# Conv, router and mixture-of-experts block on one core: the first stage rebuilt around 128-row correlations

## The chip, the cores and the metric

One core of a Trainium2 chip runs the whole kernel. The time is device microseconds of one execution; lower is better. The number that counts is the median of several executions. All work is float32 in and out; inside, many matrix products run on float32 operands or on pairs of float32r numbers ("high" and "low" parts).

## What is computed

The input `x` is 8 images of 192 channels by 16 x 16 pixels, so 2048 pixels, called tokens below. Cut to what matters:

```
x = x + conv(ln_c(x))                      # ln_c: normalise each pixel over its 192 channels
  conv(feature):
    feat_n = feature / |feature|           # unit length per pixel
    corr   = for 28 offsets (2 diagonals, a column and a row of a 7 x 7 window):
             dot(feat_n[pixel + offset], feat_n[pixel]), zero outside the image
    out    = [feature, corr] @ conv_w.T + conv_b          # 192 + 28 -> 192
t = tokens(x)
t = t + moe(ln_t(t))
  moe(xf): logits = xf @ Wg (8 experts); top 2; softmax of the two scores
    each expert takes its first 307 tokens of either choice (place by a running count)
    ye = (h[:, :512] * silu(h[:, 512:])) @ W2,  h = x @ W1 (192 -> 1024)
    out[token] += weight * ye
```

## The kernel before, in words

The kernel has a first stage (conv, router, dispatch) and a second one (eight experts, a Fori loop). Every engine has its own program, and semaphores tie them. In each engine's block at the end of its part the order of the calls is written out by hand; that order is what the change edits.

**First stage.** Tokens lie on the 128 partitions. The 2048 tokens are 16 tiles of 128; four tiles (two images) make a group, and there are four groups, g = 0 to 3. For each group:

- DVE `stats` (L649) takes mean and variance of each token, ACT `deviation` (L484) two roots, DVE `scales` (L659) small reciprocals, and ACT `features` (L490) writes the unit-length features `f`.
- PE `turn_f` (L905) transposes `f` into banks 0 and 1 (128 channels and the other 64). ACT `take_features` (L502) copies both to SBUF as `ft_a` (128 rows) and `ft_b` (64 rows), which have two buffers each and 51 zero columns at either end. For g >= 2 it waits for the conv of two groups before.
- PE `grams` (L914): for each tile, the products of its 128 pixels with a window of 230 pixels around them (WIN = 128 + 2 x 51), once over `ft_a` (L923) and once over `ft_b` (L924). ACT `take_gram` (L509) copies them out, two tiles at a time.
- SP `gram_round` (L336) writes this to DRAM with one row length and reads it back with another, so that the band around the diagonal becomes straight (`near`). POOL `correlations` (L408) picks the 28 offsets, masks them and scales them into `fc`. POOL `copy_f` (L402) has put the 64 last channels there; for g >= 2 it first waits for `turn_corr` of two groups before.
- PE `turn_corr` (L928) transposes `fc`, ACT `take_corr` (L517) copies it to `ct`, and PE `conv` (L939) makes 208 columns per tile (192 of the conv, 16 for the router): L947 with 128 rows, L948 with 93. The result lies in `both`, banks 5 and 6, for every group, so conv(g) waits until DVE has read conv(g-1).
- DVE then works through one group after another: `combine` (L684, router scores), `residual` (L691), `choose` (L710, top two), `stats_b` (L700), `find_slots` (L731), `row_scales` (L746), `spots` (L755). `find_slots` waits for PE `places` (L966, the running count over tokens), `places` for `choose`. PE `fill_table` (L985) adds the tokens of `spots` to a table of slots. After the last group DVE `indices` (L771) turns the table into lists for gather and scatter.
- ACT `deviation_b` (L521) and `normed` (L526) write the normalised token rows, POOL `double` (L429) copies a part of them once more, SP `store_rows` (L356) writes them to `rows_dram`, `store_x1` (L351) writes x to the output.

`router_sums` and `router_back` (L951, L957) make a combined router weight once; DVE `center` and `take_router` (L670, L678) take them. `keep_busy` (L898) issues dummy bf16 products of 512 columns; it stands in five places, with 14, 4, 6, 8 and 24 of them.

**Second stage.** POOL `gather` (L446) fetches the 5 x 128 rows of an expert by indirect DMAs; it waits for all `rows_out` and for `source_ready`. PE `turn_rows` (L1029) transposes the first three tiles, ACT `slots_hi` (L575) and DVE `slots_lo` (L810) split them, and the expert's products (L1059 to L1084) run. SP loads each expert's weights (1.4 MB, `load_weights`, L328), ACT and DVE split them. POOL adds the results to the output by indirect DMA (L474). When all is done, the block's end (L127 of the framework) drains each engine and has all engines meet.

Of the kernel before, what the change touches and what calls it, by code (L numbers as in the profile page):

```python
# [29 lines left out]
F32 = mybir.dt.float32  # L30
# [8 lines left out]
P = 128  # L39
# [11 lines left out]
SPAN = 2 * REACH + 1  # L51
WIN = P + 2 * REACH
# [69 lines left out]
def metaformer_kernel(nc, x, conv_wt, conv_w, wg, w1, w2, consts, out):  # L122
# [4 lines left out]
    with ExitStack() as ctx:  # L127
# [6 lines left out]
        bank = [ctx.enter_context(nc.psum_tensor(f"bank{i}", [P, 512], F32)) for i in range(5)]  # L134
# [3 lines left out]
        conv_out = both[:, :].rearrange("p (t n) -> p t n", t=TILES)  # L138
# [29 lines left out]
        ft_a = pair("ft_a", [P, GROUP + 2 * REACH])  # L168
        ft_b = pair("ft_b", [CB, GROUP + 2 * REACH])
# [58 lines left out]
        wt = [sb(f"wt{b}", [P, SLOT_TILES]) for b in range(2)]  # L228
        xh_a = sb("xh_a", [P, USED], F32R)
# [15 lines left out]
        fills = sem("fills"); before_ready = sem("before_ready"); passed = sem("passed"); v_step = sem("v_step")  # L245
# [21 lines left out]
        block = ctx.enter_context(nc.Block())  # L267
# [47 lines left out]
        def _(sp):  # L315
# [40 lines left out]
            def store_rows(g):  # L356
                sp.wait_ge(doubled, g + 1)
                sp.wait_ge(tn_ready, g + 1)
                sp.dma_start(rows_dram[g * GROUP:(g + 1) * GROUP, :].rearrange("(t p) r -> p t r", p=P),
                             row[g][:, :, :]).then_inc(rows_out, 16)  # L360
# [12 lines left out]
            store_rows(2)  # L373
            store_x1(3)
            store_rows(3)
# [13 lines left out]
        def _(pool):  # L389
# [10 lines left out]
            G.memset(conv_b[:, C + E:], 0.0).then_inc(fills, 1)  # L400

# [57 lines left out]
            pool.wait_ge(rows_out, 16 * GROUPS)  # L459
# [20 lines left out]
        def _(s):  # L480
# [28 lines left out]
            def take_gram(g):  # L509
                for h in range(2):  # L510
# [3 lines left out]
                    nc.scalar.copy(gram[g % 2][:, 2 * h:2 * h + 2, :],  # L514
                                   bank[2 + h][:, :].rearrange("p (t w) -> p t w", t=2)[:, :, 0:WIN]).then_inc(gram_sb, 1)
# [10 lines left out]
            def normed(g):  # L526

                s.wait_ge(shift_ready, g + 1)
                for n in range(g * TILES, (g + 1) * TILES):
                    last = nc.scalar.activation(row[g][:, n - g * TILES, ROW_X:ROW_B2], xt[:, n, :], ACT.Identity,  # L530
                                                bias=shift_b[:, n:n + 1], scale=rstd_b[:, n:n + 1])
                last.then_inc(tn_half, 1)
# [104 lines left out]
        def _(v):  # L637
# [484 lines left out]
```

## Time and profile before

| | us |
|---|---|
| median of 3 runs (274.39, 279.75, 280.27) | 279.75 |
| the profiled execution, its own time | 276.5 |
| its span in the trace | 274.7 |
| mean granted TensorE clock in it | 0.87 of full |

The profile shows for each engine when it was busy, what each instruction waited for, and the chain of work that ended last. PE is TensorE's matrix products, PEld its weight loads, DVE VectorE, ACT ScalarE, POOL GpSimd, SP SyncE; a q behind an engine is its queue. "x2" counts instructions: each float32 product here is two. Granted clock 1.00 is 2.4 GHz and 0.50 is 1.2 GHz.

| busy in the span | us |
|---|---|
| PE | 230.1 |
| DVE | 157.9 |
| ACT | 131.4 |
| POOL | 119.0 |

### The profile page before, as it was taken

The numbers are of one execution on the slowest core, as the hardware profiler recorded it, in microseconds if no ns is written. First come the engines' busy times: TensorE is split into PE (matmuls) and PEld (weight loads), VectorE is DVE, ScalarE is ACT, GpSimd is POOL, SyncE is SP. The second block draws the span as 40 slices with busy tenths as digits, with TensorE's granted clock in tenths as the row PEclk, the third lists the DMA queues.
The fourth block names the chain that finished last, engine by engine and source line by source line (L and its number), as shares of the span: only waits on it lengthen the run. The fifth ranks groups of instructions, "written<-read, shape, count | busy, mean of one in ns | idle before, by whom it ended". The sixth has DMA issues, their size and how long they took to land.

```text
span 274.7 us, 4475 instructions
## 1 busy us (share of the span) xinstructions
PE 230.1 (84%) x1336; PEld 198.4 (72%) x1336; DVE 157.9 (57%) x503; ACT 131.4 (48%) x324; POOL 119.0 (43%) x130
## 2 busy tenths in 40 slices
PE   7598988887485852999998999999989999999920
PEld 2346456646383421899998999989979999999910
DVE  3513004366929740299587687785875886975510
ACT  2533224252302720367575675765764866854510
POOL 1000101020200057135875876876847858146181
PEclk9755558999656896599999999999999999999985
DMA  6312120386952348203482772863944924215042
GB/s 213 109 34 66 34 65 2 84 207 207 284 166 77 121 99 266 52 9 87 84 237 58 138 202 53 195 150 46 249 95 63 237 76 43 26 17 55 1 43 27
DMA packets 25839, 29.39 MB, mean 107 GB/s; under 512 B 4739, under 2 KB 22368, under 8 KB 25824
## 3 DMA queue, kind: packets, MB, share of 16 engines
q1 hardware_dynamic: 18144, 20.16, 25.3%
q0 software_dynamic: 7680, 9.05, 19.9%
q8 instruction: 6, 0.10, 0.2%
q14 instruction: 9, 0.07, 0.1%
HBM read 19.86 MB, written 9.35 MB: 106 GB/s over the span
## 4 chain that ended last, share of the span: by engine, by line
PE 73%; issue 7%; ACT 6%; DVE 6%; DMA 3%; POOL 1%; POOLq 1%; SPq 0%; DVEq 0%; ACTq 0%
PE bank L1082 8%; PE bank L1067 7%; PE bank L1066 7%; PE bank L1063 6%; PE bank L1059 6%; PE bank L1060 6%; PE bank L923 5%; PE bank L924 5%; PE bank L1084 4%; PE both L947 3%; DMA xt<-x_tokens 3%; PE both L948 3%; PE bank L991 2%; PE both L1082 2%; PE both L1038 2%
## 5 line engine op out<-in xcount | busy, mean ns | idle before, releaser
L474 POOL DMA_INDIRECT out<-y,goal x40 | 64.5, 1613 | 41.2 <-DVE y L869 32.7
L453 POOL DMA_INDIRECT rows<-rows_dram,source x40 | 43.8, 1094 | 25.7 <-issue 11.6
L846 DVE TENSOR_TENSOR act<-bank,sil 128x308 f32<-128x308 f32 x64 | 30.6, 479 | 28.0 <-ACT sil L597 22.5
L597 ACT ACTIVATE sil<-bank 128x308 f32<-128x308 f32 x64 | 27.4, 428 | 34.4 <-PE bank L1067 29.8
L1059 PE MATMUL bank<-xh_a,hi_a 128*128 128x308 f32 x128 | 39.7, 310 | 0.7 <-ACT xh_a L580 0.7
L1066 PE MATMUL bank<-x_b,hi_b 128*128 128x308 f32 x128 | 39.8, 311 | 0.0
L1063 PE MATMUL bank<-xl_a,hi_a 128*128 128x308 f32 x128 | 39.7, 310 | 0.1
L1067 PE MATMUL bank<-x_b,lo_b 128*128 128x308 f32 x128 | 39.7, 310 | 0.0
L1060 PE MATMUL bank<-xh_a,lo_a 128*128 128x308 f32 x128 | 39.6, 309 | 0.0
L1082 PE MATMUL bank<-w,ah 128*128 128x384 f32 (+1 forms) x128 | 38.1, 362 | 0.0
L1084 PE MATMUL bank<-w,al 128*128 128x192 f32 (+1 forms) x128 | 32.1, 251 | 0.0
L838 DVE TENSOR_TENSOR al<-act,ah 128x308 fp32r<-128x308 f32 x64 | 30.1, 471 | 0.1
L590 ACT CAST ah<-act 128x308 fp32r<-128x308 f32 x64 | 28.4, 443 | 1.8 <-DVE act L846 1.4
L1059 PEld LDWEIGHTS bank<-xh_a,hi_a 128*128 128x128 f32 x128 | 24.6, 192 | 1.1 <-issue 1.0
L1066 PEld LDWEIGHTS bank<-x_b,hi_b 128*128 128x128 f32 x128 | 24.6, 192 | 0.6 <-issue 0.3
L1063 PEld LDWEIGHTS bank<-xl_a,hi_a 128*128 128x128 f32 x128 | 24.6, 192 | 0.4 <-DVE xl_a L816 0.3
L1060 PEld LDWEIGHTS bank<-xh_a,lo_a 128*128 128x128 f32 x128 | 24.6, 192 | 0.0
L1067 PEld LDWEIGHTS bank<-x_b,lo_b 128*128 128x128 f32 x128 | 24.5, 192 | 0.0
L1084 PEld LDWEIGHTS bank<-w,al 128*128 128x128 f32 (+1 forms) x128 | 23.8, 186 | 0.0
L1082 PEld LDWEIGHTS bank<-w,ah 128*128 128x128 f32 (+1 forms) x128 | 23.4, 183 | 0.2
L618 ACT ACTIVATE y_part<-bank,wt 128x192 f32<-128x192 f32 (+1 forms) x32 | 13.5, 423 | 17.2 <-PE bank L1084 12.9
L869 DVE SCALAR_TENSOR_TENSOR y<-bank,wt,y_part 128x192 f32<-128x192 f32 (+1 forms) x32 | 13.4, 418 | 13.3 <-ACT y_part L618 12.9
(134 smaller groups left out, 401.9 us busy)
## 6 DMA issues: line engine op xcount, KB each, us to landing
raw_b<-w SPq DMA_DIRECT2D x16, 256.0 KB
raw_a<-w SPq DMA_DIRECT2D x8, 512.0 KB
raw<-w SPq DMA_DIRECT2D x8, 384.0 KB
rows_dram<-row SPq DMA_DIRECT2D x4, 514.0 KB, 5.2
gram_dram<-gram SPq DMA_DIRECT2D x8, 230.0 KB, 2.7
out<-xt SPq DMA_DIRECT2D x4, 384.0 KB, 4.5
xt<-x_tokens SPq DMA_DIRECT2D x1, 1152.0 KB, 8.4
near<-gram_dram SPq DMA_DIRECT2D x8, 103.0 KB, 2.2
```

Of the source, the lines that this page charges most:

```text
L453: G.indirect_dma_start(out=rows[b][:, t, :], out_offset=None, in_=rows_dram, in_offset=bass.IndirectOffsetOnAxis(ap=source[:, n:n + 1], ax ...
L474: nc.gpsimd.indirect_dma_start(out=out, out_offset=bass.IndirectOffsetOnAxis(ap=goal[0:m, n:n + 1], axis=0), in_=y[0:m, t, :], in_offset=N ...
L590: nc.scalar.copy(ah[:, j, lo:hi], act[n % 3][:, 0:hi - lo]).then_inc(a_hi, 1)
L838: V.tensor_tensor(al[:, j, lo:hi], act[n % 3][:, 0:hi - lo], ah[:, j, lo:hi].bitcast(F32), ALU.subtract).then_inc(a_lo, 1)
L846: V.tensor_tensor(act[n % 3][:, 0:hi - lo], bank[2 * (n % 2)][:, 0:hi - lo], sil[n % 2][:, 0:hi - lo], ALU.mult).then_inc(act_ready, 1)
L1059: T.matmul(o, hi_a[b][:, cols], xh_a[:, lo:hi], start=True, stop=False)
L1060: T.matmul(o, lo_a[b][:, cols], xh_a[:, lo:hi], start=False, stop=False)
L1063: T.matmul(o, hi_a[b][:, cols], xl_a[:, lo:hi], start=False, stop=False)
L1066: T.matmul(o, hi_b[b][:, cols], x_b[:, lo:hi], start=False, stop=False)
L1067: mm = T.matmul(o, lo_b[b][:, cols], x_b[:, lo:hi], start=False, stop=True)
L1082: T.matmul(acc, ah[:, j, cols], w_2[b][:, j, :, :].rearrange("p h n -> p (h n)"), start=(j == 0), stop=(j == NH - 1))
L1084: mm = T.matmul(acc[:, 0:C], al[:, j, cols], w_2[b][:, j, 0, :], start=False, stop=(j == NH - 1), skip_group_check=True)
```

## The change

- `ft_b` has 128 partitions, of which the lower 64 hold channels and the upper 64 zeros, written once by POOL. `ft_a` and `ft_b` have four buffers, one for each group, without zero columns; two of `ft_b` lie in a buffer of gathered rows that is not yet in use.
- A tile's window in `grams` is 179 columns (SEEN = 128 + 51) within its image, in place of 230; POOL zeroes the edges of `gram` once, and the copy goes to the columns between.
- ACT copies only `ft_a`; DVE copies `ft_b` (`take_tail`).
- The conv of odd groups goes to banks 2 and 3 (`low`), that of even ones to banks 5 and 6, so conv(g) waits for the residual of g-2. conv(1) waits for all copies of grams.
- The order on PE, ACT, DVE and SP is another. DVE chooses before it makes the residual in every group; `normed` tells POOL, and POOL tells SP, in halves; the last group's rows are stored in two transfers.
- The dummy products are 20 at the start and 40 at the end of the stage, and none between (14, 4, 6, 8, 24 before).
- SP waits for all gathers of expert 1 before it loads expert 2's weights. The block is opened with `no_gpsimd_drain=True`.

```diff
+SEEN = P + REACH
-        bank = [... f"bank{i}" ... for i in range(5)]
+        bank = [... f"bank{i}" ... for i in range(2)]
+        low = ctx.enter_context(nc.psum_tensor("low", [P, 1024], F32))
+        bank += [low[:, 0:512], low[:, 512:1024]]
...
-        conv_out = both[:, :].rearrange("p (t n) -> p t n", t=TILES)
+        conv_out = [o[:, :].rearrange("p (t n) -> p t n", t=TILES) for o in (both, low)]
-        ft_a = pair("ft_a", [P, GROUP + 2 * REACH])
-        ft_b = pair("ft_b", [CB, GROUP + 2 * REACH])
+        ft_a = [sb(f"ft_a{g}", [P, GROUP])[:, :] for g in range(GROUPS)]
+        ft_b = [sb(f"ft_b{g}", [P, GROUP])[:, :] for g in range(2)]
+        ft_b += [rows[0][:, :, :].rearrange("p t r -> p (t r)")[:, h * GROUP:(h + 1) * GROUP] for h in range(2)]
-        block = ctx.enter_context(nc.Block())
+        block = ctx.enter_context(nc.Block(no_gpsimd_drain=True))
 # SP, store_rows: halves for the last group; the order
-            AHEAD = 3
-            for g in range(AHEAD):
+            for g in range(GROUPS):
                 gram_round(g)
             load_weights(0, 0)
             store_x1(0)
-            gram_round(AHEAD)
+            store_rows(0)
+            load_weights(1, 1)
             store_x1(1)
-            load_weights(1, 1)
-            store_rows(0)
+            store_rows(1)
             store_x1(2)
-            store_rows(1)
             store_rows(2)
+            store_rows(3)
             store_x1(3)
-            store_rows(3)
+            sp.wait_ge(rows_in[1][1], 16 * (SLOT_TILES - FRONT_TILES))
 # POOL
-            for b in range(2):
-                for ft in (ft_a, ft_b):
-                    G.memset(ft[b][:, 0:REACH], 0.0)
-                    G.memset(ft[b][:, REACH + GROUP:], 0.0)
...
             G.memset(conv_b[:, C + E:], 0.0).then_inc(fills, 1)
+            for g in range(GROUPS):
+                G.memset(ft_b[g], 0.0).then_inc(blank, 1)
+            for b in range(2):
...
+                    G.memset(edges[:, at:at + REACH], 0.0)
+                    G.memset(edges[:, at + REACH + 2 * SEEN:at + 2 * WIN], 0.0).then_inc(blank, 1)
             def double(g):
-                pool.wait_ge(tn_half, g + 1)
-                G.tensor_copy(row[g][:, :, ROW_B2:], row[g][:, :, ROW_B:ROW_B2]).then_inc(doubled, 1)
+                for h in range(2):
+                    t = slice(2 * h, 2 * h + 2)
+                    pool.wait_ge(tn_half, 2 * g + h + 1)
+                    G.tensor_copy(row[g][:, t, ROW_B2:], row[g][:, t, ROW_B:ROW_B2]).then_inc(doubled, 1)
 # ACT
             def take_features(g):
                 s.wait_ge(f_turned, g + 1)
-                if g >= 2:
-                    s.wait_ge(conv_done, g - 1)
-                nc.scalar.copy(ft_a[g % 2][:, REACH:REACH + GROUP], bank[0][:, :])
-                nc.scalar.copy(ft_b[g % 2][:, REACH:REACH + GROUP], bank[1][0:CB, :]).then_inc(ft_ready, 1)
+                nc.scalar.copy(ft_a[g], bank[0][:, :]).then_inc(ft_ready, 1)
             deviation(0)
             features(0)
+            take_features(0)
             deviation(1)
-            take_features(0)
             features(1)
             take_gram(0)
+            take_features(1)
             deviation(2)
-            take_features(1)
             features(2)
             take_gram(1)
-            take_corr(0)
+            take_features(2)
             deviation(3)
-            take_features(2)
             features(3)
             take_gram(2)
+            take_corr(0)
+            take_features(3)
+            take_gram(3)
             take_corr(1)
-            take_features(3)
             deviation_b(0)
+            take_corr(2)
             normed(0)
-            take_gram(3)
-            take_corr(2)
             deviation_b(1)
+            take_corr(3)
             normed(1)
-            take_corr(3)
 # DVE
+            def take_tail(g):
+                v.wait_ge(blank, g + 1)
+                v.wait_ge(f_turned, g + 1)
+                V.tensor_copy(ft_b[g][0:CB, :], bank[1][0:CB, :]).then_inc(ft_half, 1)
+            take_tail(0)
             for g in (1, 2, 3):
                 stats(g)
                 scales(g)
                 if g == 1:
                     center()
+                take_tail(g)
                 if g == 2:
                     take_router()
             for g in range(GROUPS):
                 combine(g)
+                choose(g)
+                residual(g)
+                stats_b(g)
                 if g + 1 < GROUPS:
-                    residual(g)
-                    choose(g)
+                    find_slots(g)
+                    row_scales(g)
                 else:
-                    choose(g)
-                    residual(g)
-                stats_b(g)
-                find_slots(g)
-                row_scales(g)
+                    row_scales(g)
+                    find_slots(g)
                 spots(g)
 # PE
-            BUSY_START, BUSY_FIRST, BUSY, BUSY_BEFORE, BUSY_END = 14, 4, 6, 8, 24
+            BUSY_START, BUSY_END = 20, 40
             def grams(g):
                 pe.wait_ge(ft_ready, g + 1)
+                pe.wait_ge(ft_half, g + 1)
...
-                    own = slice(REACH + t * P, REACH + (t + 1) * P)
-                    win = slice(t * P, t * P + WIN)
+                    own = slice(t * P, (t + 1) * P)
+                    start = t // 2 * PIXELS + t % 2 * (P - REACH)
+                    win = slice(start, start + SEEN)
                     T.matmul(o, fa[:, own], fa[:, win], start=True, stop=False)
                     last = T.matmul(o, fb[:, own], fb[:, win], start=False, stop=True)
             def conv(g):
                 if g == 0:
                     pe.wait_ge(conv_in, 32)
-                else:
-                    pe.wait_ge(x1_ready, g)
+                if g == 1:
+                    pe.wait_ge(gram_sb, 2 * GROUPS)
+                if g >= 2:
+                    pe.wait_ge(x1_ready, g - 1)
             turn_f(0)
             router_sums()
             grams(0)
-            router_back()
             turn_f(1)
             grams(1)
+            router_back()
             turn_f(2)
-            keep_busy(BUSY_FIRST, bank[7])
+            grams(2)
             turn_corr(0)
             conv(0)
-            grams(2)
+            turn_f(3)
+            grams(3)
             turn_corr(1)
             conv(1)
             places(0)
-            turn_f(3)
-            grams(3)
-            fill_table(0)
             turn_corr(2)
             conv(2)
+            fill_table(0)
             places(1)
-            fill_table(1)
             turn_corr(3)
             conv(3)
+            fill_table(1)
             places(2)
             fill_table(2)
-            keep_busy(BUSY, bank[0])
             places(3)
-            keep_busy(BUSY_BEFORE, bank[0])
             fill_table(3)
             keep_busy(BUSY_END, bank[0])
```

## Rows read from the trace of the kernel before

**Rows 1.** The page, granted TensorE clock in 40 equal slices of the span, in tenths
```profile
PEclk9755558999656896599999999999999999999985
```

**Rows 2.** Windows: length, then busy us (x instructions) by engine, granted clock, DMA share, GB/s
```profile
17.00:21.00 4.00, 4.00 (x9) 1.87 (x8) 0.00 (x0) 0.54 (x1) 0.00 (x0) 0.50 0.19 59
...
40.50:43.80 3.30, 3.30 (x10) 3.21 (x11) 1.07 (x6) 0.11 (x2) 1.35 (x6) 0.50 0.03 5
...
110.40:115.60 5.20, 5.18 (x19) 4.87 (x20) 1.50 (x3) 1.19 (x3) 1.00 (x1) 0.50 0.21 56
```

**Rows 3.** Groups by line, first 115 us: busy, mean ns of one, idle before
```profile
L924 PE MATMUL bank<-ft_b 64*128 64x230 f32 x32 | 14.3, 537 | 0.0
...
L948 PE MATMUL both<-conv_b,ct 93*128 93x208 f32 x32 | 10.6, 419 | 0.0
```

**Rows 4.** Chain that ended last, in order of time: start, us, what
```profile
14.32 1.06 PE bank L924 x2
...
47.06 0.58 PE bank L924 x2
...
53.11 0.35 PE both L948 x2
...
76.55 0.69 PE both L948 x2
```

**Rows 5.** Timeline of DVE: start, us, instruction, count, idle before
```profile
4.17 1.14 DVE L653 BATCH_NORM_STATS2 stat_a<-xt 128x6 f32<-128x192 f32 x4 [4.17 <-DMA xt<-x_tokens]
...
60.59 0.18 DVE L687 TENSOR_TENSOR part<-both,sd_a 128x32 f32<-128x32 f32 x1
...
65.23 0.38 DVE L707 BATCH_NORM_AGGREGATE mv_b<-stat_b 128x2 f32<-128x6 f32 x4
68.02 0.22 DVE L735 TENSOR_TENSOR place_e<-bank,onehot 128x64 f32<-128x64 f32 x1 [2.41 <-PE bank L982]
...
71.34 0.49 DVE L766 TENSOR_TENSOR tile_e<-onehot,kept_e 128x320 fp32r<-128x320 bf16 x1
```

**Rows 6.** Timeline of ACT
```profile
7.41 1.86 ACT L498 ACTIVATE f<-xt,shift_a,q_a 128x192 f32<-128x192 f32 x4 [1.25 <-DVE shift_a L667]
...
21.80 0.54 ACT L514 COPY gram<-bank 128x460 f32<-128x460 f32 x1 [3.71 <-PE bank L924]
...
26.04 0.58 ACT L507 COPY ft_b<-bank 64x512 f32<-64x512 f32 x1
```

**Rows 7.** Timeline of PE
```profile
11.07 0.59 PE L954 MATMUL bank<-wg_a,ones_f 128*128 128x8 f32 x2
...
23.55 0.48 PE L910 MATMUL bank<-cst,f 128*128 128x128 f32 x1
...
25.10 0.42 PE L911 MATMUL bank<-cst,f 128*64 128x128 f32 x1
...
85.31 1.90 PE L991 MATMUL bank<-tile_e,lane_e 128*128 128x40 f32 x8 [3.73 <-DVE tile_e L766]
...
94.64 5.35 PE L902 MATMUL bank<-ones 128*128 128x512 bf16 x24
```

**Rows 8.** Timeline of POOL
```profile
27.45 0.89 POOL L416 TENSOR_TENSOR picked<-near,cst 128x28 f32<-128x28 f32 x4 [11.69 <-DMA near<-gram_dram]
...
93.36 0.58 POOL L431 COPY row<-row 128x256 f32<-128x256 f32 x1 [7.83 <-ACT row L530]
98.50 1.25 POOL L453 DMA_INDIRECT rows<-rows_dram,source  x1 [4.57 <-DMA rows_dram<-row]
```

**Rows 9.** Waits, 100 to 125 us: who waited for whom, total us, times, longest
```profile
PE both L1038 <- DMA rows<-rows_dram,source: 8.2, 1, 8.2
```

**Rows 10.** Timeline of the SP queue
```profile
99.29 0.50 SPq L331 DMA_DIRECT2D raw_b<-w  x1
```

**Rows 11.** Instructions of one line: count, ns min/median/max, first and last start
```profile
L385 SPq EVENT_SEMAPHORE  x1: 17/17/17, 271.2 to 271.2; - x1
...
L127 POOLq DRAIN  x1: 9658/9658/9658, 264.8 to 264.8; - x1
...
L127 SPq DRAIN  x1: 13/13/13, 271.8 to 271.8; - x1
```

More of the change, by code:

```diff
@@ L132, in sem @@
             return ctx.enter_context(nc.semaphore(name))
-        bank = [ctx.enter_context(nc.psum_tensor(f"bank{i}", [P, 512], F32)) for i in range(5)]
+        bank = [ctx.enter_context(nc.psum_tensor(f"bank{i}", [P, 512], F32)) for i in range(2)]
+        low = ctx.enter_context(nc.psum_tensor("low", [P, 1024], F32))
+        bank += [low[:, 0:512], low[:, 512:1024]]
+        bank.append(ctx.enter_context(nc.psum_tensor("bank4", [P, 512], F32)))
         both = ctx.enter_context(nc.psum_tensor("both", [P, 1024], F32))
@@ L400, in _ @@
             G.memset(conv_b[:, C + E:], 0.0).then_inc(fills, 1)
+            for g in range(GROUPS):
+                G.memset(ft_b[g], 0.0).then_inc(blank, 1)
+            for b in range(2):
+                edges = gram[b][:, :, :].rearrange("p t w -> p (t w)")
+                for h in range(2):
+                    at = 2 * h * WIN
+                    G.memset(edges[:, at:at + REACH], 0.0)
+                    G.memset(edges[:, at + REACH + 2 * SEEN:at + 2 * WIN], 0.0).then_inc(blank, 1)
             def copy_f(g):
@@ L429, in double @@
             def double(g):
-                pool.wait_ge(tn_half, g + 1)
-                G.tensor_copy(row[g][:, :, ROW_B2:], row[g][:, :, ROW_B:ROW_B2]).then_inc(doubled, 1)
+                for h in range(2):
+                    t = slice(2 * h, 2 * h + 2)
+                    pool.wait_ge(tn_half, 2 * g + h + 1)
+                    G.tensor_copy(row[g][:, t, ROW_B2:], row[g][:, t, ROW_B:ROW_B2]).then_inc(doubled, 1)
             copy_f(0)
@@ L458, in _ @@
             pool.wait_ge(source_ready, 1)
-            pool.wait_ge(rows_out, 16 * GROUPS)
+            pool.wait_ge(rows_out, 16 * (GROUPS + 1))
             gather(0)
@@ L513, in take_gram @@
                     s.wait_ge(gram_done, 2 * g + h + 1)
-                    nc.scalar.copy(gram[g % 2][:, 2 * h:2 * h + 2, :],
-                                   bank[2 + h][:, :].rearrange("p (t w) -> p t w", t=2)[:, :, 0:WIN]).then_inc(gram_sb, 1)
+                    at = 2 * h * WIN + REACH
+                    nc.scalar.copy(to[:, at:at + 2 * SEEN].rearrange("p (t w) -> p t w", t=2),
+                                   bank[2 + h][:, :].rearrange("p (t w) -> p t w", t=2)[:, :, 0:SEEN]).then_inc(gram_sb, 1)
             def take_corr(g):
@@ L529, in normed @@
                 for n in range(g * TILES, (g + 1) * TILES):
-                    last = nc.scalar.activation(row[g][:, n - g * TILES, ROW_X:ROW_B2], xt[:, n, :], ACT.Identity,
+                    done = nc.scalar.activation(row[g][:, n - g * TILES, ROW_X:ROW_B2], xt[:, n, :], ACT.Identity,
                                                 bias=shift_b[:, n:n + 1], scale=rstd_b[:, n:n + 1])
-                last.then_inc(tn_half, 1)
+                    if n % 2:
+                        done.then_inc(tn_half, 1)
             def split_hi(half, b, which):
@@ L686, in combine @@
                 v.wait_ge(conv_done, g + 1)
-                then(V.tensor_tensor(part[:, :, :], conv_out[:, :, C + E:NW],
+                then(V.tensor_tensor(part[:, :, :], conv_out[g % 2][:, :, C + E:NW],
                                      sd_a[:, tiles(g)].unsqueeze(2).broadcast_to([P, TILES, E]), ALU.mult))
-                then(V.tensor_tensor(score[:, :, :], conv_out[:, :, C:C + E], part[:, :, :], ALU.add))
+                then(V.tensor_tensor(score[:, :, :], conv_out[g % 2][:, :, C:C + E], part[:, :, :], ALU.add))
             def residual(g):
@@ L694, in residual @@
                     n = g * TILES + t
-                    last = V.scalar_tensor_tensor(out=xt[:, n, :], in0=conv_out[:, t, 0:C],
+                    last = V.scalar_tensor_tensor(out=xt[:, n, :], in0=conv_out[g % 2][:, t, 0:C],
                                                   scalar=norm[:, n:n + 1], in1=xt[:, n, :],
@@ L907, in turn_f @@
                     pe.wait_ge(ft_ready, g)
+                    pe.wait_ge(ft_half, g)
                 pe.wait_ge(f_ready, g + 1)
```

23 lines of the change are left out of this document (15 added, 8 removed).

## The prediction, made before the changed kernel was timed

> **What bounds the kernel now.** I read the page first. The granted clock by slices [rows 1] is at its lower level (5) from the third to the sixth slice (14 to 41 us), lowered again around the twelfth and the seventeenth (75 to 89 and 103 to 117 us), and full behind that: the experts run at full clock from about 116 us, and nothing in the change touches their work. So the question is when they start and what lies behind them. They start at 110.4 us, at half clock until 115.6 [rows 2]. Ahead of that PE waits 8.2 us for gathered rows [rows 9]; ahead of the gathers POOL waits 4.6 us for the last stored rows [rows 8].
>
> The chain of waits in order of time shows that up to 81 us the stage is PE's: products of `grams` and `conv` one after another, with copies of ACT of 0.6 us between [rows 4, 6]. DVE's timeline shows the other side. A group costs it 60.59 to 65.61 (combine to `stats_b`) and 68.02 to 71.83 (`find_slots` to `spots`), 5.02 + 3.81 = 8.83 us, with 2.4 us of waiting for PE between [rows 5]. Four such groups are 35.3 us. Whatever happens on PE, this is the floor of the back part.
>
> **Grams.** One product (two instructions) of 230 columns takes 1.06 us at half clock and 0.58 at full [rows 4]. The conv's of 208 columns takes 0.69 and 0.35 [rows 4], and 4 x 208 columns at 1.2 and 2.4 GHz are just 0.69 and 0.35. By that count 230 columns should take 0.77 and 0.38; grams pay 0.29 and 0.20 on top. The two differ in the rows of the second product: 64 in grams, 93 in conv [rows 3]. In the windows PEld is busy under half of the grams' stretch and nearly all of the conv's [rows 2], so in grams weight loads wait for the product ahead. I take it that the change from a 128-row to a 64-row product is what costs this, and that 128-row products of zeros lose it. Then a product of 179 columns takes 4 x 179 columns: 0.60 at half, 0.30 at full, and a round of 8 takes 4.8 or 2.4 us, where it took 8.5 or 4.7. If the extra stays, 0.60 + 0.29 = 0.89, and a round takes 7.1 or 4.0. I take the former, as the 93-row product is the nearest row; the latter is a rival below.
>
> TensorEngine Tiling, section Key Properties, in the Trainium skill says that changing the tiling mode, not just the tile, drains TensorE. By that rule the 64-row product would drain the array twice per tile, and the sum is the one taken; without it, it is the rival's. The trace agrees as far as 64-row pairs pay 0.29 us and 93-row pairs nothing.
>
> **The front part, new.** Start as now: features(0) ready at 9.27 us [rows 6]. Then each round must pass through transposes (2.0 us at half clock, 23.55 to 25.52 [rows 7]; 1.1 at full by the same columns), DVE's new copy of 64 x 512, and the chain stats, deviation, scales, features, which is 7.41 + 1.86 - 4.17 = 5.1 us [rows 5, 6]. The DVE copy is shown nowhere. ACT's is 0.58 [rows 6]; I take 0.6, and bound it by 0.3 and 1.2; it is in the path three times, so -1 to +2 us. A round is 6.8 to 7.7 us, I take 7.25. PE's own round is transposes, copy, grams: 4.1 to 7.4 us, so it is hidden behind that chain. `router_back` (1.9 us at half clock, before 23.55 [rows 7]) and `take_router` cost 0.6 between them. features(3) are then ready at 9.27 + 3 x 7.25 + 0.6 = 31.6. `router_sums` cannot start before 11.07 [rows 7], its loads' landing, and doesn't lengthen the round. ACT then copies grams(2) (2 x 0.48) and `ct` (0.6): conv(0) at 33.3. PE has waited there, so I price it at half clock, 8 x 0.69 = 5.5, with the clock rising toward its end (it had risen after the conv of 40.5 to 43.8, [rows 2] and [rows 1]): to 38.0. turn_f(3) 1.1, copy 0.6, and combine(0) begins at 39.8.
>
> What hides the rest: POOL's memsets of `ft_b` and edges (about 3 us by the sizes) lie ahead of 9.3 us, when POOL's first work comes. The corr round trip starts with the second copy of a round (21.80 + 0.54) and ends at 27.45, 5.1 us [rows 6, 8], plus 1.5 on POOL; corr(0) is there by about 25, its user turn_corr(0) at 28. copy_f(2), queued on POOL ahead of correlations(1), waits for that turn_corr, still some 10 us ahead of need. Four `ft` buffers and the second conv output take away waits that would otherwise stand there; they are priced in the order above, and nothing else is gained.
>
> **The back part, new.** DVE is then the bound. Group 0 waits for places(0), which on PE comes after grams(3) and conv(1). From turn_f(3)'s end: copy 0.6, grams 2.4, turn_corr 0.6, copy 0.6, conv 2.8, places 0.2 at full clock, 7.3 us with the handovers. DVE needs 0.6 + 5.0 = 5.7: a stall of 1.7. At half clock it is 0.6 + 4.8 + 1.1 + 0.6 + 5.5 + 0.3 = 12.9, a stall of 7.2. I take 1.7, as the clock has just risen. In groups 1 to 3 places comes in time even at half clock: per group PE has turn_corr, copy, conv, fill_table, places = 9.4 us with its slack of one group, against 8.83 on DVE. The last group loses `seen` (0.45) and gains a wait for the root of ACT (0.45), since row_scales is first. spots(3) ends at 39.8 + 35.3 + 1.7 = 76.8. PE idles there, so fill_table(3) is at half: 1.9 + 0.2 [rows 7], 78.9. `indices` 0.7: 79.6. The rows of normed(3) are ready earlier (about 76), their store takes 98.50 - 93.94 = 4.6 us before POOL starts [rows 8], perhaps 4 for the second half: 80. First gather at 80.5.
>
> **The experts' start.** The third gather now starts 2.9 us after the first and lands by 108.2 with the weights of expert 2 beside it (issued at 99.3 [rows 10]), 6.8 us later. New: starts 83.4, lands 86.4 to 90.2, wherever the new wait of SP puts it. But PE has 40 dummy products in its queue ahead of `turn_rows`. 24 took 5.35 us at full clock, 0.22 each [rows 7]; at half 0.43. They start at 78.9 after idling. The experts ran 5.2 us at half before the clock rose [rows 2], so I take 5.1 us at half (12) and 28 at full (6.2): 90.2. The dummies, not the gathers, end last; so SP's wait is worth 0 here, up to 3.8 if the dummies were gone. Its own cost: expert 2's weights are issued at about 95, not 80, land by 101 to 103, and are first touched after expert 0, near 108. First expert product: 90.2 + 0.95 (transposes at full) + 0.65 (copy) = 91.8, at full clock.
>
> Before, it was 110.4 at half until 115.6. The same 20 products of 308 columns at full take 2.8 us, so the equal start is 112.8. Gain 21.0 us.
>
> **The end.** SP has its last wait over at 271.2 and its drain at 271.8, while POOL's drain runs from 264.8 for 9.66 us, to 274.5 [rows 11]. Without it the engines meet at about 272.0: 2.7 us. Bounds 0 and 2.8.
>
> **Sum.** 276.5 - 21.0 - 2.7 = 252.8 us, against the profiled execution's own time. That one is 3.25 us below the median of the three shown, which spread over 6; I add nothing for it, but it opens the range upward.
>
> **Rivals.**
> - *A, half clock through the front and conv(1).* For: grams held half clock from 14 to 41 us [rows 1]. Against: where products came without gaps, as in the conv at 40.5, it was full by their end, and the new grams have none inside a round. Price: combine(0) at 43.2 (7.7 per round, conv 5.5, turn 2.0), stall 7.2: 3.4 + 5.5 = 8.9 later, 261.7.
> - *B, the extra of grams stays (it belongs to their columns, or to both operands from one buffer).* Rounds of PE at half are 2.0 + 0.6 + 7.1 = 9.7, over the chain. combine(0) at 49.0, stall 3.1: 10.6 later, 263.4.
> - *C, the clock is kept full right from the 20 dummies.* Three rounds at 6.8 and a conv(0) at 2.8 put combine(0) 3.3 earlier, fill_table takes 1.1 less, so the dummies start at 74.5 and take 8.9: experts from 85.1, 6.7 earlier, 246.1, with the gathers just in time. Against: PE idles 3 us and more in every round.
> - *D, slower than before: expert 2's weights run late, and all after it.* SP's queue holds every later load behind the wait for expert 1's gathers. If loads ran one expert late, each of seven experts would wait for 1.4 MB, 6 us and more: 42 us against the gain of 23.7, 294 us or so. It decides once the load lands after 108. Against: 5 us or more of slack at expert 2, and later loads keep their present place behind the splits.
> - *E, `no_gpsimd_drain` removes no time.* 255.5.
>
> **Chances.** The forecast 0.60 (248 to 258 of its own, with E in it), A 0.17, B 0.08, C 0.08, D 0.02, other mishaps 0.05. The range 246 to 263 takes in A and C. A measurement tells about 2% apart from no change, 5.6 us, so all but D and the worst mishaps are faster: faster 0.94, same 0.03, slower 0.03.
>
> **What would show it.** Right: L924 as 128*128 with 179 columns, and product pairs 0.60 or 0.30 us apart; combine of group 0 near 40; DVE without waits from then but one of some 2 us at L735's line; dummies ending near 90 and no wait for gathers; no long POOL drain. Wrong: pairs near 0.9; DVE waiting for places in each group; PE waiting for gathered rows or for w_lo in experts 1 and 2.

## The result and the profile after

| | before | after |
|---|---|---|
| median of 10 runs | 278.86 us (274.39 to 280.27) | 249.81 us (248.43 to 250.92) |
| the same without slower executions | 276.60 us (4 runs) | 249.81 us (all 10) |
| profiled execution | 276.5 us | 249.5 us, span 247.7 us |

Some executions of a kernel come out over 1.5% slower than its fastest one, at a lower granted clock; apart from the first row of the table and executions named singly, all ratios and times below leave them out.

The ratio is 0.9033, with a 95% interval of 0.8988 to 0.9078; by the medians it is 26.8 us. The forecast was 252.8 us in a range of 246 to 263. The time lies inside, 3 us below the forecast. So the comparison to make is of places, not of the sum.

The page first: the span, and the granted clock in 40 slices of 6.2 us. Where [rows 1] have the lower level from the third to the sixth slice, there are now only single lowered slices between full ones. The lower level comes back with conv(3), which runs at half clock from 53.5 to 58.8 us, and stands at 62 to 80 us, where PE has little to do.

```profile
span 247.7 us, 4499 instructions
PEclk9979799976555999999999999999999999999995
```

One window (columns as in [rows 2]), within the grams of group 0:

```profile
13.30:15.20 1.90, 1.90 (x8) 1.90 (x8) 1.09 (x8) 0.74 (x2) 0.00 (x0) 0.50 0.00 0
```

It is at half clock. PE's timeline gives the price of a product, at L952 first at half clock (13.33) and then at full (37.29):

```profile
13.33 0.81 PE L952 MATMUL low<-ft_a 128*128 128x179 f32 x2
13.93 0.80 PE L953 MATMUL low<-ft_b 128*128 128x179 f32 x2
...
31.78 0.59 PE L978 MATMUL both<-conv_a,ft_a 128*128 128x208 f32 x2 [1.58 <-ACT ct L536]
...
37.29 0.47 PE L952 MATMUL low<-ft_a 128*128 128x179 f32 x2
37.59 0.47 PE L953 MATMUL low<-rows 128*128 128x179 f32 x2
...
73.66 1.90 PE L1022 MATMUL bank<-tile_e,lane_e 128*128 128x40 f32 x8 [6.66 <-DVE tile_e L790]
75.39 11.12 PE L928 MATMUL bank<-ones 128*128 128x512 bf16 x40
86.34 0.27 PE L1066 MATMUL both<-cst,rows 128*128 128x128 f32 x1
87.82 0.38 PE L1087 MATMUL bank<-xh_a,hi_a 128*128 128x308 f32 x1 [0.66 <-ACT xh_a L598]
```

From start to start a product takes 0.60 us at half clock and 0.30 at full, where it took 1.06 and 0.58 [rows 4]. conv(0) begins after 1.58 us of waiting and yet at full clock, and has ended by 34.7, when the next transposes start. The 40 dummies run from 75.39 to 86.5, and `turn_rows` follows with no wait. DVE's timeline, beside [rows 5]:

```profile
10.64 0.68 DVE L692 COPY ft_b<-bank 64x512 f32<-64x512 f32 x1 [3.06 <-PE bank L938]
...
17.63 0.68 DVE L692 COPY ft_b<-bank 64x512 f32<-64x512 f32 x1 [3.07 <-PE bank L938]
...
36.43 0.17 DVE L711 TENSOR_TENSOR part<-both,sd_a 128x32 f32<-128x32 f32 x1
...
43.71 0.23 DVE L759 TENSOR_TENSOR place_e<-bank,onehot 128x64 f32<-128x64 f32 x1 [2.13 <-PE bank L1013]
...
47.36 0.18 DVE L711 TENSOR_TENSOR part<-low,sd_a 128x32 f32<-128x32 f32 x1
...
56.05 0.18 DVE L711 TENSOR_TENSOR part<-both,sd_a 128x32 f32<-128x32 f32 x1
```

A round of the front part is 17.63 - 10.64 = 7.0 us, DVE's new copy 0.68. The back part begins at 36.43 with one wait for PE, 2.13 us in group 0; a group is 56.05 - 47.36 = 8.69 us with no wait. POOL's timeline, beside [rows 8], has the first gather 21.4 us sooner (77.06 against 98.50):

```profile
77.06 1.73 POOL L469 DMA_INDIRECT rows<-rows_dram,source  x1 [4.04 <-DVE goal L805]
```

At the end of the program, the instructions of two lines on SP's queue (count, ns, first and last start) replace the long drain of [rows 11]:

```profile
L395 SPq EVENT_SEMAPHORE  x1: 17/17/17, 247.1 to 247.1; - x1
...
L128 SPq EVENT_SEMAPHORE  x2: 17/17/17, 247.5 to 247.6; - x2
```

The engines meet 0.5 us after SP's last wait, where it was 3.5 us. The last expert product starts 24.0 us sooner (238.27 against 262.29), and 24.0 + 3.0 is the 27.0 us between the two profiled executions.

### The profile page after: what moved, and what is told of

Read it like the earlier page. It is cut to its first block, busy times and chain, and to the rows that moved or that the text cites. A ratio compares the mean times of both kernels' runs of the same rounds, so it can differ in the third digit from the quotient of the medians.

```text
span 247.7 us, 4499 instructions
## 1 busy us (share of the span) xinstructions
PE 208.2 (84%) x1340; PEld 191.7 (77%) x1340; DVE 160.7 (65%) x507; ACT 128.3 (52%) x320; POOL 123.8 (50%) x138
## 4 chain that ended last, share of the span: by engine, by line
PE 57%; DVE 20%; issue 10%; ACT 9%; POOL 2%; DMA 1%; DVEq 0%; ACTq 0%; POOLq 0%
PE low L1110 5%; PE bank L1110 4%; PE bank L1094 3%; PE bank L1091 3%; PE bank L1087 3%; PE low L1095 3%; PE bank L1095 3%; PE low L1094 3%; PE bank L1088 3%; PE low L1091 3%; PE low L1088 3%; PE low L1087 3%; ACT f L514 3%; PE low L1112 2%; PE bank L1112 2%
## 5 line engine op out<-in xcount | busy, mean ns | idle before, releaser
L1087 PE MATMUL bank<-xh_a,hi_a 128*128 128x308 f32 x64 | 19.9, 311 | 0.7 <-ACT xh_a L598 0.7
L1094 PE MATMUL bank<-x_b,hi_b 128*128 128x308 f32 x64 | 19.7, 308 | 0.2 <-issue 0.2
L1091 PE MATMUL bank<-xl_a,hi_a 128*128 128x308 f32 x64 | 19.7, 308 | 0.1
L1095 PE MATMUL bank<-x_b,lo_b 128*128 128x308 f32 x64 | 19.6, 306 | 0.0
L1095 PE MATMUL low<-x_b,lo_b 128*128 128x308 f32 x64 | 19.6, 306 | 0.0
L1094 PE MATMUL low<-x_b,hi_b 128*128 128x308 f32 x64 | 19.6, 306 | 0.0
L1088 PE MATMUL low<-xh_a,lo_a 128*128 128x308 f32 x64 | 19.5, 304 | 0.0
L1110 PE MATMUL low<-w,ah 128*128 128x384 f32 x64 | 19.5, 368 | 0.0
L1091 PE MATMUL low<-xl_a,hi_a 128*128 128x308 f32 x64 | 19.4, 304 | 0.0
L1088 PE MATMUL bank<-xh_a,lo_a 128*128 128x308 f32 x64 | 19.4, 303 | 0.0
```

The lines of the kernel that those rows point to most:

```text
L1087: T.matmul(o, hi_a[b][:, cols], xh_a[:, lo:hi], start=True, stop=False)
L1088: T.matmul(o, lo_a[b][:, cols], xh_a[:, lo:hi], start=False, stop=False)
L1091: T.matmul(o, hi_a[b][:, cols], xl_a[:, lo:hi], start=False, stop=False)
L1094: T.matmul(o, hi_b[b][:, cols], x_b[:, lo:hi], start=False, stop=False)
L1095: mm = T.matmul(o, lo_b[b][:, cols], x_b[:, lo:hi], start=False, stop=True)
L1110: T.matmul(acc, ah[:, j, cols], w_2[b][:, j, :, :].rearrange("p h n -> p (h n)"), start=(j == 0), stop=(j == NH - 1))
```

## The experiments

Three groups of runs, each on one chip, with the kernel before beside them. That one took 273.5, 273.7 and 273.2 us in them, and 276.6 in the runs of the result, so kernels are best compared within a group; a difference across groups is uncertain by some 3 us. The theory: of the 1.06 us of a gram product 0.29 was the change between 128-row and 64-row products (0.20 of 0.58 at full clock); with it gone the front part is held by the chain of features, the back part by DVE, and the experts begin when the dummies end. The chief rivals: the 64 rows are no cost, or cost by themselves; the order of work gave the gain; the gathers set the start.

### First group of runs (kernel before: 273.5 us)

**a_64rows**: the new kernel with the second product of a gram back on 64 rows.

```diff
-                fa, fb = ft_a[g], ft_b[g]
+                fa, fb = ft_a[g], ft_b[g][0:CB, :]
```

> The changed kernel with one thing undone: the second product of grams takes 64 rows again (the lower half of the same buffer). Theory (a change between 128-row and 64-row products costs the extra): a pair of products 0.60 + 0.29 = 0.89 us apart at half clock and 0.30 + 0.20 = 0.50 at full, a round of 8 in 7.1 or 4.0 us. A front round is then PE's, some 9.7 us at half clock in place of 7.0, and the clock stays low longer; 256 to 262 us against 249.8. Rival (the extra belonged to the 230 columns or to the place of the windows): pairs stay at 0.60 and 0.30, 249.8 us within noise.

Measured: 263.76 us (260.98 to 264.61), ratio 0.9618 (0.9536 to 0.97). That is 14 us above the 249.81 of the result, or 16 by the ratios to the kernel before (0.9618 against 0.9033), and 1.8 above the top of what was expected. All four executions have a mean granted clock of 0.873 to 0.882, where the new kernel has 0.912 to 0.929. It is also 9.8 us below the kernel before: that is what all the rest of the change is worth without the 128 rows. PE's timeline:

```profile
22.13 0.96 PE L953 MATMUL low<-ft_b 64*128 64x179 f32 x2
23.02 0.97 PE L952 MATMUL low<-ft_a 128*128 128x179 f32 x2
...
48.23 0.57 PE L952 MATMUL low<-ft_a 128*128 128x179 f32 x2
48.73 0.57 PE L953 MATMUL low<-rows 64*128 64x179 f32 x2
```

From start to start 0.89 us at half and 0.50 at full, the predicted extra of 0.29 and 0.20. The expectation said that the clock would stay low longer, without a price for it: it is half from 13.9 to 44.6 us, where the new kernel's slices read 7, 9, 7, 9, 9, 9.

**b_128rows**: the kernel before, order and 230 columns as they were, with `ft_b` of 128 partitions and zeros in the upper 64 (POOL clears the buffers at the start; ACT's first copy of features and PE's first grams wait for that).

```diff
-        ft_b = pair("ft_b", [CB, GROUP + 2 * REACH])
+        ft_b = pair("ft_b", [P, GROUP + 2 * REACH])
...
+            for b in range(2):
+                G.memset(ft_b[b][:, :], 0.0).then_inc(blank, 1)
...
-                nc.scalar.copy(ft_b[g % 2][:, REACH:REACH + GROUP], bank[1][0:CB, :]).then_inc(ft_ready, 1)
+                nc.scalar.copy(ft_b[g % 2][0:CB, REACH:REACH + GROUP], bank[1][0:CB, :]).then_inc(ft_ready, 1)
```

> The kernel before with one thing done: ft_b has 128 rows, the lower half channels and the rest zeros, windows of 230 columns and the old order. Theory: pairs 0.77 us apart at half clock (1.06 before) and 0.39 at full (0.58), a round of 8 in 6.1 or 3.1 us (8.5 or 4.7). Grams are on the chain of waits there, so 2.4 us in each of the two rounds at half clock and 1.6 in the two at full, 8 us, and more if the clock rises sooner in unbroken products: 265 to 271 us against 278.9. Rival (the extra belongs to 230 columns or to both operands from one buffer): 278 to 280 us.

Measured: 258.77 us (258.13 to 261.49), ratio 0.9459 (0.9353 to 0.9565). Alone, in the old order, this part is worth 14.8 us, where the expectation priced 8 and left room for an earlier rise of the clock. PE's timeline and two windows:

```profile
15.49 0.97 PE L929 MATMUL bank<-ft_a 128*128 128x230 f32 x2
16.26 0.97 PE L930 MATMUL bank<-ft_b 128*128 128x230 f32 x2
...
23.06 0.55 PE L929 MATMUL bank<-ft_a 128*128 128x230 f32 x2
23.45 0.55 PE L930 MATMUL bank<-ft_b 128*128 128x230 f32 x2
```

```profile
13.80:17.60 3.80, 3.80 (x10) 3.38 (x11) 1.75 (x12) 2.19 (x5) 0.40 (x1) 0.50 0.00 0
18.10:24.00 5.90, 4.75 (x30) 4.35 (x30) 2.58 (x16) 3.65 (x9) 0.00 (x0) 1.00 0.41 110
```

0.77 and 0.39 us from start to start: 4 x 230 columns at the two levels, nothing on top. And after 3.8 us of such products the clock is full (it rose at 17.7), where the kernel before held half until 43.9. That was not for want of work. One window of the kernel before, from its first gram through `router_back` to the next transposes:

```profile
13.20:25.30 12.10, 12.10 (x32) 7.15 (x32) 4.17 (x27) 3.23 (x8) 0.40 (x1) 0.50 0.18 48
```

PE was busy for all of these 12.1 us, at half clock. The mean granted clock is 0.898 to 0.921 in the four executions with 128 rows and at most 0.883 in the 17 of the kernel before beside them. So the products are shorter, and with them the clock is up sooner; if the first is worth the 8 us that were priced for it, the second is worth some 7 (an estimate), which the expectation had named but not priced.

**b_nodrain** and **a_drain**: `no_gpsimd_drain` put into the kernel before, and taken out of the new one.

```diff
-        block = ctx.enter_context(nc.Block())
+        block = ctx.enter_context(nc.Block(no_gpsimd_drain=True))
```

> The kernel before with no_gpsimd_drain=True alone. Theory: the end follows SP's last wait by 0.5 us in place of 3.5, so 2.7 to 3.0 us less, 276 against 278.9. Rival (the time before the end is needed by something else, as the transfers' completion): no change.

Measured: 271.59 us (270.9 to 272.46), ratio 0.9944 (0.987 to 1.0018). That is 1.9 us less, and inconclusive by its time alone, as the interval takes in 1. In its trace the end follows SP's last wait by 0.9 us (268.2 to 269.1), where it was 3.5.

> The changed kernel with POOL's drain back. Theory: 2.7 to 3.0 us more than 249.8, 252.7. Rival: no change, and then the 0.5 us between SP's last wait and the end in the changed kernel has another reason.

Measured: 253.02 us (251.69 to 254.01), 3.2 over the new kernel's 249.81, which is from the runs of the result; by the ratios to the kernel before (0.9205 against 0.9033) it is 4.7. Instructions of the line that ends the program:

```profile
L128 POOLq DRAIN  x1: 9818/9818/9818, 242.0 to 242.0; - x1
...
L128 SPq EVENT_SEMAPHORE  x1: 17/17/17, 252.0 to 252.0; - x1
```

POOL's drain lasts to 251.8 and the end follows it, 3.2 us behind SP's own drain (248.8). The traces say 3 us and the times 3.2 to 4.7; rival E falls.

### Second group of runs (kernel before: 273.7 us)

**a_64grouped**: 64 rows again, but the four 128-row products of a round first and then the four 64-row ones, so that a round has two changes and not eight. It begins the sums of a bank in another order, so the correlations, and the routing that depends on them, are other than the reference's.

```diff
-                fa, fb = ft_a[g], ft_b[g]
...
+                fa, fb = ft_a[g], ft_b[g][0:CB, :]
+                for part in range(2):
+                    for t in range(TILES):
...
+                        ft = (fa, fb)[part]
+                        last = T.matmul(o, ft[:, own], ft[:, win], start=(part == 0), stop=(part == 1), skip_group_check=True)
```

> The changed kernel with 64-row second products, but in another order: in each round the four 128-row products first, then the four 64-row ones, so the row count changes twice a round and not eight times. The sums are the same. Theory (the change of row count costs): the products stand 0.60 (half clock) or 0.30 us (full) apart, but for one extra of 0.2 to 0.3 a round or two; 249.5 to 252 us. Rival (a 64-row product costs it by itself): the second half of each round at 0.89 or 0.50 apart, and between 249.8 and the 263.8 us of the kernel with 64 rows in turn, some 257.

Measured: 249.82, 254.82, 255.42 and 257.21 us, with mean granted clocks of 0.922, 0.898, 0.880 and 0.883. There is no ratio for it; the trace is of the last. PE's timeline, then a window:

```profile
20.83 2.72 PE L954 MATMUL low<-ft_a 128*128 128x179 f32 x8 [0.89 <-ACT ft_a L520]
23.48 2.75 PE L954 MATMUL low<-ft_b 64*128 64x179 f32 x8
26.17 0.59 PE L994 MATMUL bank<-conv_a,back_a 128*128 128x8 f32 x2
...
44.98 1.45 PE L954 MATMUL low<-ft_a 128*128 128x179 f32 x8 [0.89 <-ACT ft_a L520]
46.36 1.48 PE L954 MATMUL low<-rows 64*128 64x179 f32 x8
```

```profile
20.90:26.10 5.20, 5.20 (x16) 4.48 (x16) 2.27 (x14) 2.60 (x7) 1.37 (x6) 0.50 0.21 41
```

Four 128-row products with one change at their end take 23.48 - 20.83 = 2.65 us at half, which is 4 x 0.597 + 0.27, and 46.36 - 44.98 = 1.38 at full, 4 x 0.303 + 0.17. Some 0.08 us of each is the first product after a wait, which the new kernel pays too. The four 64-row ones with the change back take 26.17 - 23.48 = 2.69 us at half, 0.30 over four products. So a product of 64 rows costs no more than one of 128; each change of row count does. TensorEngine Tiling, section Key Properties, in the Trainium skill says that changing the tiling mode drains TensorE; the trace agrees, at some 0.2 to 0.3 us a change here at half clock.

The fastest execution took what was expected, 249.5 to 252, at the new kernel's mean clock. In the traced one, 7.4 us longer, PE was busy for the whole of 20.9 to 26.1, and in the same way of 30.9 to 36.2, and the clock stayed half (until 42.2). So in this order the clock came up late in some executions and not in others. The kernel before, b_128rows and a_64rows show together that 64-row products in turn with 128-row ones keep the clock down, and that gaps are not the reason. Whether the changes do it or the 64 rows themselves, a_64grouped does not settle.

**a_early**: the new kernel without SP's wait for expert 1's gathers, so that the later weights start early.

```diff
-            sp.wait_ge(rows_in[1][1], 16 * (SLOT_TILES - FRONT_TILES))
```

> The changed kernel without SP's wait for expert 1's gathers, so expert 2's weights are loaded beside the first gathers. Theory (the 40 dummy products end last, at 86.3 us, while the third gather has landed at about 83.5): the third gather lands up to 3.6 us later, 87.1 at most, so 0 to 0.8 us: 249.8 to 250.6. Rival (the gathers decide): 3 us or more, 253.

Measured: 248.84 us (247.56 to 249.86), ratio 0.9091 (0.9045 to 0.9138): not to be told from the unedited kernel (249.81 in the result's runs, 247.95 in the third group). PE's timeline:

```profile
77.44 11.59 PE L927 MATMUL bank<-ones 128*128 128x512 bf16 x40
88.87 0.27 PE L1065 MATMUL both<-cst,rows 128*128 128x128 f32 x1
```

The third gather started at 82.60. `turn_rows` follows the dummies at 88.87 with no wait, so the rows had landed before. SP's wait is worth nothing while 40 dummies stand there.

**a_end0** and **a_end20**: 40 dummies made none and 20 (the line of a_end20; a_end0 has 0).

```diff
-            BUSY_START, BUSY_END = 20, 40
+            BUSY_START, BUSY_END = 20, 20
```

> The changed kernel with no dummy products at the end of the stage. Theory: PE turns the rows when the third gather lands, 83.6 us, at half clock, so the first product comes at 85.8 and some 5 us at half clock cost 2.4: as good as a start at 88.2 where it was 87.8. 250.2 us, within 1 of the changed kernel. Rival (the dummies stand in the way, and the clock matters little, as ACT and DVE bound the first products anyway): 247.5.

> The changed kernel with 20 dummy products at the end in place of 40. Theory: they start at 75.4, 11 of them at half clock and 9 at full, and end at 82; the third gather lands at 83.6, PE still at full clock: 2.7 us less than with 40, 247.1. Rival (the clock falls again in the gap, or rises later with fewer dummies, as it does in some executions): 249 to 250.5 with a wide spread.

Measured: 250.08 us (248.81 to 250.54) with none and 247.68 us (246.3 to 248.98) with 20. `turn_rows` in PE's timeline, of a_end0 and then, behind its dummies, of a_end20:

```profile
85.50 0.48 PE L1066 MATMUL both<-cst,rows 128*128 128x128 f32 x1 [8.00 <-DMA rows<-rows_dram,source]
```

```profile
77.69 7.04 PE L928 MATMUL bank<-ones 128*128 128x512 bf16 x20
...
85.97 0.33 PE L1066 MATMUL both<-cst,rows 128*128 128x128 f32 x1 [1.25 <-DMA rows<-rows_dram,source]
```

Without dummies the rows can be turned at 85.50, but PE has waited 8 us and works at half clock until 92.8; with 20 the wait is 1.25 us. 40 cover the wait and run past it. The two times lie 2.4 us apart, and a_early, with 40 but without SP's wait, between them.

### Third group of runs (kernel before: 273.2 us)

**a_same**: the new kernel, unedited, so that this group has its own measure.

> The changed kernel again, unedited, as the measure for the three beside it on this chip. 249.8 us, within 1.

Measured: 247.95 us (245.84 to 248.52), ratio 0.906 (0.8995 to 0.9124).

**a_oneconv**: both convolution outputs in one bank, and conv(g) waits for residual(g - 1).

```diff
-        conv_out = [o[:, :].rearrange("p (t n) -> p t n", t=TILES) for o in (both, low)]
+        conv_out = [o[:, :].rearrange("p (t n) -> p t n", t=TILES) for o in (both, both)]
...
-                if g >= 2:
-                    pe.wait_ge(x1_ready, g - 1)
+                if g >= 1:
+                    pe.wait_ge(x1_ready, g)
```

> The changed kernel with every conv result in banks 5 and 6 again, so conv(g) waits for the residual of g-1. Theory (the second output keeps PE ahead of DVE in the back part): conv(1) is not held up, as residual(0) ends at 40.0 and it starts at 40.5; but conv(2) must wait for residual(1) at 51.0 in place of 44.9, and places(1) stands behind it on PE, which find_slots(1) wants at 52.4. 2.8 us of conv at full clock or 5.5 at half and fill_table make a stall of 3 to 7 us in groups 1 and 2 each: 256 to 264 us. Rival (DVE bounds the back part whatever PE does): 249.8.

Measured: 258.98 us (258.68 to 259.58), ratio 0.9492 (0.9455 to 0.9529): 11.0 us on top of a_same (10.5 between the two profiled executions). DVE's timeline, then one line of PE's:

```profile
57.64 0.22 DVE L759 TENSOR_TENSOR place_e<-bank,onehot 128x64 f32<-128x64 f32 x1 [5.11 <-PE bank L1013]
```

```profile
51.00 1.06 PE L978 MATMUL both<-conv_a,ft_a 128*128 128x208 f32 x2 [6.82 <-DVE xt L719]
```

PE and DVE now wait for each other: PE 6.8 us for DVE's residual, then DVE 5.11 us for PE's places, and in the next group (71.43) the same again with 4.98: together 10.1 us. The second output is what lets DVE run without waits in groups 1 to 3.

**a_places**: places(0) ahead of conv(1) instead of behind it.

```diff
-            conv(1)
             places(0)
+            conv(1)
```

> The changed kernel with places(0) ahead of conv(1) on PE and nothing else. Theory: it has all that it needs at 38.2 us and fits into PE's wait for ct (0.76 us); find_slots(0) no longer waits 2.1 us, and as DVE bounds the back part, all of it is kept: 247.7. Rival (PE or the gathers take the 2 us back later): 249.8.

Measured: 246.47 us (245.87 to 247.1), ratio 0.9031 (0.8993 to 0.9068): 1.5 below a_same. The intervals of the two ratios overlap, but the trace shows DVE's one wait gone:

```profile
41.74 0.19 DVE L759 TENSOR_TENSOR place_e<-bank,onehot 128x64 f32<-128x64 f32 x1
```

**a_best**: the same, with 22 dummies for 40.

> Both: places(0) ahead of conv(1), and 22 dummy products at the end in place of 40. Theory: the two gains add, 2.1 + 2.1 us: 245.6 us, below both kernels. Rival: they don't add, as the gathers' landing is the bound behind the dummies: 247.5.

Measured: 245.51 us (244.22 to 247.38), ratio 0.8989 (0.8935 to 0.9042). It has the lowest median of all, 2.4 us below the changed kernel in the same group. The two gains add only in part:

```profile
74.84 6.31 PE L928 MATMUL bank<-ones 128*128 128x512 bf16 x22
82.99 0.33 PE L1066 MATMUL both<-cst,rows 128*128 128x128 f32 x1 [1.84 <-DMA rows<-rows_dram,source]
...
84.52 0.60 PE L1087 MATMUL bank<-xh_a,hi_a 128*128 128x308 f32 x1 [0.66 <-ACT xh_a L598]
```

The dummies end at 81.15 and the rows come 1.84 us later, and the experts start at half clock (0.60 for a product that takes 0.38 at full). In this execution the second half of conv(0) ran at half clock too, so that combine(0) began at 38.10, where it was 36.66 in a_same. The time is 1.0 us below a_places, a difference that these runs don't tell from none.

## Why the prediction came out as it did

**Grams: right, for the stated reason.** Pairs at 0.60 and 0.30 us as forecast, and with 64 rows 0.89 and 0.50. Rival B, with its 263.4, falls as a forecast. As a price it was good: a_64rows took 263.76, with combine(0) at 47.1 and a stall of 3.7 where B has 49.0 and 3.1.

**The front part's rounds: right in the profiled execution.** 7.0, 7.0 and 7.15 us against 7.25 (6.8 to 7.7); the copy 0.68 against 0.6. features(3) ended at 30.46 against 31.6.

**The term that missed: "I price it at half clock", conv(0).** It ran at full: 31.78 to 34.68, 2.9 us where 4.7 were taken. That is 1.8 us of the 3.4 by which combine(0) came early (36.43 against 39.8); the rounds gave 1.1 and a shorter handover 0.4. The step took [rows 1] of the old grams as the clock's level for the new ones. But the old grams had held it down themselves: b_128rows, with nothing else changed, had it full from 17.7 us. Rival C had the full clock in the front part, but wanted it without a break, and put the end at 246.1; the new kernel is at half clock in most of grams(0) and of grams(2), and again from conv(3) on. Rival A falls altogether: in none of the nine traces of this front part does combine(0) come as late as its 43.2.

**How much of this is one execution's luck.** Nine traces have this order in the front part, and combine(0) begins between 36.43 us in the profiled execution of the result, the earliest, and 38.71 (a_end20). In a_drain and a_best the clock fell within conv(0), after PE had waited 3.25 us ahead of it, and "half clock" was right for half of it. From PE's timeline of a_drain:

```profile
32.45 0.52 PE L978 MATMUL both<-conv_a,ft_a 128*128 128x208 f32 x2
...
34.02 0.90 PE L979 MATMUL both<-conv_b,ct 93*128 93x208 f32 x2
```

In a_early, a_end0 and a_end20 conv(0) was at full clock, but all of grams(0) had run at half. The copies of grams then held up the next round, which took 8.2 to 8.6 us. The prediction called PE's round "hidden behind that chain"; at half clock it was not. From ACT's timeline of a_early:

```profile
14.32 1.86 ACT L513 ACTIVATE f<-xt,shift_a,q_a 128x192 f32<-128x192 f32 x4 [1.25 <-DVE shift_a L684]
...
17.73 0.46 ACT L530 COPY gram<-low 128x358 f32<-128x358 f32 x1 [1.20 <-PE low L952]
...
22.83 1.86 ACT L513 ACTIVATE f<-xt,shift_a,q_a 128x192 f32<-128x192 f32 x4 [1.25 <-DVE shift_a L684]
```

So the front part of this kernel is a range of some 2 us and not one number.

**The back part: right, slightly mis-sized.** DVE is the bound, 8.69 a group against 8.83, one stall of 2.13 against 1.7 for the cause named; a_places removes it and takes 1.5 us less. a_oneconv shows that the rest hangs on the second output, which the prediction priced only as "taking away waits": 11.0 us.

**The experts' start: right as to what sets it.** The dummies end last, SP's wait is worth nothing, fill_table takes 1.90 at half, 40 dummies 11.1 against 11.3. The first product came at 87.82 against 91.8: 3.4 us from the front part and 0.6 from small terms.

**The equal start overstated the gain by 1.0 us.** "112.8" took the old half-clock products at their full-clock length and nothing else. By it the experts start 25.0 us sooner; their last product comes 24.0 sooner. The prediction took 2.4 us for the first twenty products at full clock instead of half. From the first of them to the start of the next twenty it was 116.19 - 110.42 = 5.77 us before and 91.80 - 87.82 = 3.98 now, which gives back 1.8. PE's timeline, then DVE's:

```profile
88.32 0.41 PE L1091 MATMUL bank<-xl_a,hi_a 128*128 128x308 f32 x1
88.91 0.41 PE L1094 MATMUL bank<-x_b,hi_b 128*128 128x308 f32 x1 [0.18 <-issue]
```

```profile
87.71 0.56 DVE L842 TENSOR_TENSOR xl_a<-both,xh_a 128x384 fp32r<-128x384 f32 x1 [7.90 <-ACT xh_a L598]
88.29 0.56 DVE L845 TENSOR_TENSOR x_b<-bank,x_b 64x384 fp32r<-64x384 f32 x1
```

L1091 and L1094 start as DVE's two splits end (88.27 and 88.85), and these take 0.56 us each in both kernels, whatever PE's clock. That is 0.6 of the 1.0 us. In the rest of expert 0 the two kernels keep the same distance, 24.4 us; the other 0.4 is lost in later experts, and its cause is open.

**The end: 3.0 against 2.7,** and a_drain gives 3.2 to 4.7. Rival D (loads one expert late) does not show: nothing in the experts waits for weights, and a_early gains nothing.

Together 3.4 + 0.6 - 1.0 + 0.3 = 3.3 us, the difference between 252.8 and 249.5, the profiled execution's time, against which the sum was made.

**How the parts add.** In the first group 128 rows alone take 14.8 us off the kernel before, and all the rest without them 9.8 (a_64rows): 24.6, where the whole change took 26.8. Undone one at a time in the new kernel, the second output costs 11.0 us and the drain 3.2, which is already more than those 9.8. So the rest is worth more once the rows are changed, or its parts lean on each other; no run tells which.

**My expectations of experiments left the clock without a price.** b_128rows gained more than the 8 us that were priced, a_64rows lost 1.8 us more than its range allowed, and three of four executions of a_64grouped lay above its range. The first two had named the clock.

**Open:** whether 64 rows or the changes between row counts keep the clock down; b_nodrain's gain as a time; what the narrower windows, DVE's copy of `ft_b` and the order of the calls are worth singly; whether 22 dummies are better than 40 behind the moved places(0).

## What to carry to other kernels

Where a 64-row product alternates with 128-row ones, fill its operands up with zeros, or at least keep equal row counts together: the first saves the change and, here, brought the full clock earlier too. When an edit makes PE's work denser, work out the clock of the stages behind it anew, and give the result as a range, as executions of one kernel differ in it. Find the engine that is the floor of a stage, issue the small products that it waits for ahead of the large ones, and set the number of dummies by the landing that they wait for.

## What the runs showed of the hardware that was not expected

- A change of row count between fp32 products cost 0.29 us at half clock and 0.20 at full where they alternate (a_64rows), and 0.2 to 0.3 at half where they are grouped (a_64grouped); the 64-row product itself nothing extra.
- In the kernel before PE was busy for 12.1 us without a break, most of it in 128-row and 64-row products in turn, and stayed at half clock; 3.8 us of 128-row products in their place, half of them with 64 rows of zeros, were followed by full clock (b_128rows).
- Executions of one kernel differ in when the clock changes: in nine traces of the same front part conv(0) ran wholly at full clock in seven and half at full clock in two.
- POOL's drain at the end lasts 9.65 to 9.82 us in the kernel before, b_128rows and a_drain, and held the end up by about 3.
